# First layer of a language tower on one Trainium2 core: unit 1's roots inside unit 0's product, its remainder ahead of other work

**Profile.** One profiled execution on the slowest core, in us unless ns is written; L12 is line 12 of the kernel. 1 busy time (PEld: TensorE's weight loads), 2 busy tenths in 40 slices (PEclk: granted clock), 3 DMA queues, 4 the chain that ended last, 5 costly groups with the idle time before them and its releaser, 6 DMA issues.

```text
span 417.6 us, 6375 instructions
## 1 busy us (share of the span) xinstructions
PE 390.4 (93%) x1994; PEld 316.0 (76%) x1994; DVE 352.5 (84%) x850; ACT 325.4 (78%) x555; POOL 261.0 (63%) x389
## 2 busy tenths in 40 slices
PE   5798879999999999999999998999998999988995
PEld 2586568888888888888888887878786877765873
DVE  4887689888988898889888888999987899879885
ACT  1263688999999998889878765578879999978983
POOL 0575787778777878777777566486421664444452
PEclk9999999999999999999999998999999999999999
DMA  6900012222122311222222000000000000000001
GB/s 195 362 3 0 2 26 28 51 51 52 28 48 52 51 34 46 50 49 33 48 50 52 1 0 2 1 2 1 2 2 1 1 2 13 15 13 13 14 13 26
DMA packets 15849, 14.94 MB, mean 36 GB/s; under 512 B 9796, under 2 KB 10568, under 8 KB 15560
## 3 DMA queue, kind: packets, MB, share of 16 engines
q1 hardware_dynamic: 15816, 14.54, 14.5%
HBM read 13.42 MB, written 1.11 MB: 35 GB/s over the span
## 4 chain that ended last, share of the span: by engine, by line
PE 71%; DVE 13%; ACT 6%; issue 4%; DMA 2%; SPq 2%; POOL 1%; POOLq 0%; DVEq 0%; ACTq 0%
PE ps L1498 63%; PE ps L1521 4%; DMA hh<-in_tokens 2%; ACT w_all L868 1%; DVE hid L1384 1%; PE ps L1529 1%; DVE stats L1002 1%; DVE hh L1285 1%; ACT ezf L828 1%; SPq L417 1%; DVE kstat L1225 1%; ACT x L862 1%; DVE qmax L1237 1%; SPq L421 1%; DVE x L1241 1%
## 5 line engine op out<-in xcount | busy, mean ns | idle before, releaser
L703 ACT ACTIVATE hid<-ps,b_fold 128x512 f32<-128x512 f32 x128 | 84.0, 681 | 21.3 <-PE ps L1498 20.8
L1076 DVE TENSOR_TENSOR hid_lo<-hid,hid_hi 128x1024 fp32r<-128x1024 f32 x64 | 78.7, 1229 | 25.2 <-ACT hid_hi L708 25.0
L1498 PE MATMUL ps<-xn_hi,w_all 128*128 128x512 f32 x256 | 87.4, 402 | 0.6 <-DVE xn_lo L1071 0.6
L1498 PE MATMUL ps<-hid_hi,w_all 128*128 128x512 f32 x256 | 85.0, 393 | 0.0
L708 ACT ACTIVATE hid_hi<-hid 128x1024 fp32r<-128x1024 f32 x64 | 67.9, 1061 | 2.0
L1498 PEld LDWEIGHTS ps<-xn_hi,w_all 128*128 128x128 f32 x256 | 48.4, 189 | 10.8 <-issue 0.9
L1498 PEld LDWEIGHTS ps<-hid_hi,w_all 128*128 128x128 f32 x256 | 48.1, 188 | 9.9
L1498 PE MATMUL ps<-xn_lo,w_all 128*128 128x512 f32 x128 | 49.9, 390 | 0.0
L1498 PE MATMUL ps<-hid_lo,w_all 128*128 128x512 f32 x128 | 49.8, 389 | 0.0
L1498 PE MATMUL ps<-hid_hi,ew 128*128 128x512 f32 x137 | 42.6, 400 | 0.6 <-ACT memT L806 0.4
L1002 DVE BATCH_NORM_STATS2 stats<-ps 128x6 f32<-128x128 f32 x160 | 35.2, 281 | 2.8 <-PE ps L1521 2.8
(11 more groups left out here) (231 smaller groups left out, 927.9 us busy)
## 6 DMA issues: line engine op xcount, KB each, us to landing
rstd_row<-roots SPq DMA_DIRECT2D x29, 256.0 KB, 4.1
hh<-in_tokens SPq DMA_DIRECT2D x8, 256.0 KB, 8.1
hid<-in_w SPq DMA_DIRECT2D x1, 1024.0 KB, 7.7
rstd_row<-in_w SPq DMA_DIRECT2D x1, 1024.0 KB, 10.3
out<-hh SPq DMA_DIRECT2D x7, 128.0 KB, 2.0
ew_raw<-in_expert_w SPq DMA_DIRECT2D x1, 512.0 KB, 9.4
roots<-rstd SPq DMA_DIRECT2D x29, 2.0 KB, 1.4
ew_raw<-in_expert_w SPq DMA_DIRECT2D x1, 256.0 KB, 9.6
```

The lines of the kernel that those rows point to most:

```text
L703: act.activation(hid[:, j % 2, f, :], bank[f], ACT.Gelu, bias=b1_fold[:, j // B * F + f:j // B * F + f + 1]).then_inc(gelu_done, 1)
L1076: dve.tensor_tensor(hid_lo[:, j % 2, 2 * p:2 * p + 2, :], hid[:, j % 2, 2 * p:2 * p + 2, :], hid_hi[:, j % 2, 2 * p:2 * p + 2, :].bitcast( ...
L1498: return pe.matmul(out, lhsT, rhs, start=start, stop=stop)
```

**Old kernel.**

- median of 3 runs: 419.63 us (419.25 to 420.95)
- the profiled execution: 419.37 us, span 417.6 us
- TensorE busy: 390.4 us (93%)
- VectorE busy: 352.5 us (84%)
- ScalarE busy: 325.4 us (78%)
- GpSimd busy: 261.0 us (63%)
- granted TensorE clock: 0.995

**Task.**

```python
def _L0_tok_ref(tokens, emb, ...):            # BATCH 8, SEQ 512, D_MODEL 128, N_LAYERS 4
    x = emb[tokens]
    x = x + _fast_memory(x, mask, W_upd, b_upd, W_f, b_f, decay_param)
    x = _ln(x, norm_g, norm_b)
    for i in range(N_LAYERS):
        h = _ln(x, cms_ln_g[i], cms_ln_b[i])
        h = gelu(einsum('bsd,df->bsf', h, cms_W1[i]) + cms_b1[i])      # 128 -> 512
        h = einsum('bsf,fd->bsd', h, cms_W2[i]) + cms_b2[i]            # 512 -> 128
        x = x + h
    return einsum('bsd,dv->bsv', x, head_W) + head_b
# behind it: attention over the sequence (4 heads), then 8 experts with top-2 gates
```

**Modification.** TensorE: unit 1's roots are spread behind the first two of unit 0's four column blocks; the turn of row 4 moves from ahead of `up(1)` to behind it, with the spread of unit 2's roots after it; the centring of layer 3's weights moves from unit 0 to behind `up(1)`. VectorE: in units 0 and 1, `x_lo` of the next unit comes directly behind `h_lo(j, 0)`, and the statistics of unit 3 and the input norm of row 6 + j follow it. ScalarE: the affine of row 5 + j goes behind the fourth gelu, the rounding of layer 2's weights behind the fourth gelu of unit 0, that of layer 3's behind the second gelu of unit 1. No operation is added or removed.

```diff
@@ -769,11 +769,11 @@
                         hidden_hi_of(j, f // 2)
                     if f == 1 and j < L * B - 1:
                         xhi(j + 1)
-                    if f == 1 and j < 2:
+                    if f == 3 and j < 2:
                         affine(5 + j)
-                    if f == 2 and j == 0:
+                    if f == 3 and j == 0:
                         w1_hi(2)
-                    if f == 3 and j == 0:
+                    if f == 1 and j == 1:
                         w1_hi(3)
                     if f == 1 and j == L * B - 1:
                         z_hi(0, 0)
@@ -1180,14 +1180,14 @@
                 if j >= L * B - 4:
                     head_out(j - (L * B - 4))
                 h_lo(j, 0)
-                if j < 2:
-                    norm(6 + j)
-                if j == 0:
-                    row_stats(3, place_ffn(3) + 1)
                 if j >= L * B - 4:
                     head_moments(j - (L * B - 4))
                 if j < L * B - 1:
                     x_lo(j + 1)
+                if j == 0:
+                    row_stats(3, place_ffn(3) + 1)
+                if j < 2:
+                    norm(6 + j)
                 if j == L * B - 1:
                     z_lo(0, 0)
                 h_lo(j, 1)
@@ -1631,10 +1631,10 @@
             keep_clock_at(B - 1, bank[2])
             pe.wait_ge(w1_lo_ready, 1)
 
-            def up(j):
+            def up(j, parts=range(F)):
 
                 pe.wait_ge(xlo_ready, j + 1)
-                for f in range(F):
+                for f in parts:
                     if j:
                         pe.wait_ge(gelu_done, j * F + (f + 1 - F))
                     hi = w_all[:, j // B, 0, f, 0, :].bitcast(fp32r)
@@ -1672,16 +1672,21 @@
                 last.then_inc(head_done, 1)
 
             for j in range(L * B):
-                if 0 < j and j + 3 < B:
+                if 1 < j and j + 3 < B:
                     turn(x[:, j + 3, :], x0_ready, j + 4, place_ffn(j + 3), every_fourth=True)
                 elif B <= j + 3 and j + 3 < L * B:
                     turn(x[:, (j + 3) % B, :], x_ready, j + (4 - B), place_ffn(j + 3), every_fourth=True)
-                up(j)
-                if j + 1 < SPREAD_BY_PE:
-                    broadcast(place_ffn(j + 1) % 4, place_ffn(j + 1))
                 if j == 0:
+                    up(0, (0, 1))
+                    broadcast(place_ffn(1) % 4, place_ffn(1))
+                    up(0, (2, 3))
                     centre_w1(2)
                     turn(x[:, 3, :], x0_ready, 4, place_ffn(3), every_fourth=True)
+                else:
+                    up(j)
+                if j == 1:
+                    turn(x[:, 4, :], x0_ready, 5, place_ffn(4), every_fourth=True)
+                    broadcast(place_ffn(2) % 4, place_ffn(2))
                     centre_w1(3)
                 if j < 2:
                     broadcast(place_in(6 + j) % 4, place_in(6 + j))
```

**Outcome.** The edit hardly moved the run time (-0.39%).

| | before | changed |
|---|---|---|
| median | 419.66 us (22 runs) | 418.50 us (22 runs) |
| ratio changed / before | | 0.9961, 95% interval 0.9942 to 0.9980 |
| the profiled execution | 419.37 us, span 417.6 us | 416.95 us, span 415.1 us |
| its granted TensorE clock | 0.995 | 0.996 |

The ratio is that of the mean times: by it the kernel became 0.39% faster (1.6 us), which is clear of the noise, since the interval leaves out 1. The medians are 0.28% (1.2 us) apart. One disturbed run of 487.58 us is left out of the ratio.

What follows compares the result with a forecast made beforehand. TensorE, saturated in the layers, was taken as the bound; its two idle waits total 2.54 us. 2.54 - 0.2 - 0.4 = 1.9 us gain, so 419.63 - 1.9 = 417.7 us, range 416.9 to 419.3.

Steps and rivals of the forecast that it cites:

- the two pauses: TensorE between the first products of units 0 and 2: idle 1.67 us before row 4's turn, 0.87 us before a spread.
- the end of the layers: TensorE stays saturated after units 0 to 2, so the 1.9 us gain should reach the kernel's end.
- the time that x_lo takes: VectorE ahead of unit 1's product: x_lo takes 0.67 us, after 1.22 us for hid_lo.
- Unit 1's remainder part: x_lo of unit 1 on VectorE ends near 51.1 instead of 53.92; TensorE then waits about 0.2 us, not 1.67.
- unit 1's rounded part: Ready as soon as ScalarE finishes hid_hi at 49.18, because the spread comes more than a microsecond earlier.
- The wait ahead of unit 2: Behind unit 1's product, TensorE's 0.87 us wait shrinks to about 0.4, filled by layer 3's centring.
- Unit 3's roots: Row must come about 2 us earlier; only 1 us earlier loses half a microsecond; as late as before could give 420.0 us.

**Why the prediction was right, and what it had not seen.**

**The main cause.** TensorE's work is the same before and after, and it is the engine that sets the time of the layers (between 110 and 230 us it is busy all the time in both kernels). Before, it stood still 1.67 us ahead of row 4's turn, waiting for VectorE's statistics, and 0.87 us ahead of a spread, waiting for unit 2's multiplication; changed, 0.37 us ahead of that spread and 0.14 us ahead of unit 1's product, whose weight load waited for x_lo. That is 2.54 us less 0.51. Unit 2's product came 2.01 us earlier relative to unit 0's (14.17 instead of 16.18 us), and the last unit's multiplication was still 2.00 us earlier. The prediction had 1.9 us for this: the same two pauses, less 0.2 and 0.4 that would stay. Its mechanism held: the two pauses, what would be left of them, and the end of the layers to which the gain travels. It was lucky in one step, the time that x_lo takes, and the medians show less than it forecast; both are told below.

**Unit 1's remainder part no longer queues.** The prediction said that x_lo of unit 1 (VectorE's subtraction that makes the remainder of the unit's input) would end near 51.1 and that TensorE would then wait about 0.2 us. It ended at 51.06, and the product started at 51.11, 0.14 us behind the end of the last spread. One time on the way was off without consequence: unit 1's rounded part, which was to be ready at 49.18, was ready at 49.71, while VectorE was busy with hid_lo until 50.46. With VectorE's old order put back alone, unit 1's product started 2.02 us later: this order is necessary. It is not sufficient: alone in the kernel before, it gave a ratio of 1.0022 (0.9999 to 1.0045), no gain. x_lo then took 1.75 us, and the turn ahead of unit 1's product waited 1.88 us for the statistics that now followed x_lo.

**The wait ahead of unit 2.** The prediction put about 0.4 us in place of 0.87; measured 0.37.

**Unit 3's roots.** The prediction feared that their trip through HBM would come only 1 us earlier, or as late as before, with all the gain lost (420.0 us). They were asked for 1.77 us earlier, and the multiplication that uses them started at 62.14, 2.21 us earlier, straight behind VectorE's work before it. So that did not come about.

**The parts are worth more together than alone.** Undone one at a time in the changed kernel, they delayed unit 2's product by 3.6 us (VectorE's order, 1.7 us of it slow clock), 1.67 us (the early spread), 0.47 us (the turn behind unit 1's product) and 0.24 us (ScalarE's order, without the rounding of layer 3's weights); each number is from one profiled execution. Even without the slow clock the sum is far above 2.0 us: without VectorE's order nothing of the gain was left (unit 2's product 17.73 us from unit 0's, 1.7 of it slow clock, against 16.18 before), and without the early spread only 0.34 us of it. Neither the early spread nor the turn's new place was tried alone in the kernel before.

**What the prediction had not seen: a collision on the way.** It read the early spread only as having unit 1's rounded part ready in time; by VectorE's queue alone that is worth 0.6 us. It was worth 1.67. With the spread behind the whole of unit 0's product, x_lo met GpSimd's 512-wide subtraction and took 1.75 us instead of 0.69; with that subtraction moved a row later, x_lo took 0.68 us at the same place and unit 1's product started 1.08 us earlier. In the changed kernel VectorE's hid_lo (the remainders of unit 0's hidden values, just ahead of x_lo) starts at 49.23, half a microsecond ahead of GpSimd's last small operation of a row (49.78), which then takes 0.73 instead of 0.20 us; so the subtraction behind it is issued at 50.47, behind x_lo (50.37), and the subtraction pays (1.74 us) instead of x_lo. With the late spread hid_lo started at 49.91, behind the small operation (49.87), and the subtraction, issued at 50.02, was 1.05 us ahead of x_lo. So the prediction was lucky here: it gave x_lo its undisturbed 0.67 us without asking what GpSimd did beside it. The Trainium skill, "SBUF — State Buffer", section "SBUF: two separate sides", says that a VectorE operation with two SBUF inputs and a GpSimd operation that reads SBUF exclude each other for a whole instruction, and that the one that starts first goes first. The trace with the late spread agrees: GpSimd's 1.27 us became 2.24 beside a hid_lo of 1.24, and x_lo then ended about 0.6 us after the subtraction did.

**Why the medians show less than forecast.** The forecast of 417.7 us lies 0.8 us below the measured median of 418.50, since its sum has no term for the clock. The two profiled spans differ by 2.5 us, the mean times by 1.6, the medians by 1.16. At equal granted clock the gain is the predicted one: with a clock of 0.994 to 0.996 the kernel before took 419.25 us (median of 19 runs taken beside the experiments) and the changed one 417.29 (7 runs), 1.96 us less; with 0.990 to 0.992, 420.78 (12 runs) and 418.70 (10 runs), 2.1 us less. Only 8 of 21 runs of the changed kernel were at 0.994 or above, 19 of 32 of the kernel before, so its median falls among the slower-clocked ones. By the profiles, a granted clock of 0.995 or 0.996 is one stretch of low clock that costs about 1.7 us, at the end of the layers. The kernel with the early spread put back, at 0.990, lost this there and once more at 372 to 378 us, 3 x (0.44 + 0.13) = 1.7 us, by these windows (window, us, busy of PE, PEld, DVE, ACT, POOL, granted clock, DMA share, GB/s):

```profile
372.00:375.00 3.00, 2.33 (x8) 2.07 (x9) 1.53 (x5) 0.69 (x2) 1.27 (x1) 0.56 0.00 0
375.00:378.00 3.00, 3.00 (x13) 2.39 (x12) 2.11 (x6) 2.08 (x4) 0.00 (x0) 0.87 0.00 0
```

Whether the change makes such runs more frequent these runs don't settle: of the 22 runs of the kernel before in the result, whose clocks are not on record, 12 took under 420 us and 10 over 420.5, and 8 of 21 against 12 of 22 can be chance. The further 0.4 us of the profiles entered at the end of the layers, where the clock falls in both.

**What to carry to other kernels.**

When a saturated engine has two short pauses, sum the pauses, subtract those that the new order leaves, and expect the rest at the end: 2.54 less about 0.6 gave 1.9, and 2.0 was measured. Look for all the queues on the way: here the gain came from the producer's spread early, the consumer's remainder ahead of other work, and the waiting turn behind the product together, and VectorE's new order alone gave nothing. When an operation on VectorE moves, check which GpSimd operation runs beside it, since here a hid_lo that started 0.6 us later was enough to make the next VectorE operation take 1.75 us instead of 0.69.

**What the runs showed of the hardware.**

- A pause of TensorE of about 2 us, between dense stretches, could cost twice: behind 2.17 us (the changed kernel with VectorE's old order) and behind 1.88 us (the kernel before with VectorE's new order) the clock was granted at 0.57 over four microseconds, about 1.7 us of lost work; behind 1.67 us (the kernel before) and 1.84 us (the changed kernel with the late spread) the profiled execution shows no such fall. The length of the pause alone does not tell: a pause of 1.5 us at the end of the layers was followed by a fall in seven of the eight profiles, and not in the eighth, where the whole execution was granted 1.0. Each of these is one execution.
- Executions of one kernel come in groups by granted clock: before, 419.25 us at 0.994 to 0.996 and 420.78 at 0.990 to 0.992, 1.5 us apart, about what one fall of the clock costs. A gain of 0.5% is seen better at equal clock than in the medians.
- VectorE's subtraction of 128x512 took 0.68 us undisturbed and 1.75 us beside GpSimd's; GpSimd's took 1.27 us undisturbed and 2.24 or 1.74 us beside VectorE's. The time in which one held the other up shows in the profile as busy time of the one that waited, not as idle time.
